# A three-stage fp32 kernel on one core: the passages between its stages rearranged

**Profiler page.** How to read it: one execution, slowest core, us unless ns; L and a number is a source line. 1 busy time by engine, 2 the same in 40 slices (tenths; PEclk the granted TensorE clock), 3 DMA queues, 4 the chain that set the end, 5 groups by cost and what they waited for, 6 DMA issues and landing times. The chain is left out here.

```text
span 10276.5 us, 72612 instructions
## 1 busy us (share of the span) xinstructions
PE 8572.0 (83%) x18068; PEld 3320.8 (32%) x18068; DVE 9963.5 (97%) x5624; ACT 9179.3 (89%) x6857; POOL 8875.8 (86%) x3274
## 2 busy tenths in 40 slices
PE   2888888888888888888888888888888887998899
PEld 0333333333333333333333333333333332443333
DVE  8999999999999999999999999999999998999999
ACT  2999999999999999999999999999999997888776
POOL 2898888888988988988888888888988886777998
PEclk9999999999999999999999999999999998999999
DMA  8788888888888888888888888888888876444776
GB/s 321 149 157 153 155 155 158 158 158 160 158 158 158 160 159 158 153 158 158 159 158 159 154 158 159 159 159 158 158 158 158 158 140 127 183 184 169 275 282 258
DMA packets 442069, 1751.41 MB, mean 170 GB/s; under 512 B 23888, under 2 KB 130384, under 8 KB 392784
## 3 DMA queue, kind: packets, MB, share of 16 engines
q0 software_dynamic: 278528, 1110.51, 60.8%
q1 hardware_dynamic: 163152, 636.41, 16.5%
HBM read 391.58 MB, written 201.33 MB: 58 GB/s over the span
## 5 line engine op out<-in xcount | busy, mean ns | idle before, releaser
L565 PE MATMUL chain<-dx,mats 128*128 128x512 f32 x10240 | 4972.1, 631 | 926.7 <-ACT chain L615 925.9
L506 POOL TENSOR_TENSOR m<-m,u 128x2048 f32<-128x2048 f32 x1024 | 4319.2, 4327 | 192.8 <-ACT m L597 191.8
L565 PEld LDWEIGHTS chain<-dx,mats 128*128 128x128 f32 x10240 | 1913.1, 196 | 3985.4 <-ACT chain L615 2087.9
L694 DVE SCALAR_TENSOR_TENSOR acc_a<-m,kt,acc_a 128x2048 f32<-128x2048 f32 x1344 | 3162.5, 2353 | 37.4 <-POOL m L502 2.2
L615 ACT ACTIVATE chain<-chain,gap_r 128x1024 f32<-128x1024 f32 x2560 | 2696.7, 1088 | 225.7 <-PE chain L565 224.4
L694 DVE SCALAR_TENSOR_TENSOR acc_a<-t,kt,acc_a 128x2048 f32<-128x2048 f32 x1024 | 2411.9, 2355 | 34.2
L477 POOL DMA_DIRECT2D t<-u x1024 | 1473.5, 1551 | 651.9 <-ACT t L597 634.8
L502 POOL TENSOR_TENSOR m<-u,m 128x2048 f32<-128x2048 f32 x384 | 1702.4, 4433 | 0.0
L597 ACT ACTIVATE t<-dx,gap_l 128x2048 f32<-128x2048 f32 x768 | 1541.4, 2007 | 0.4 <-issue 0.4
L565 PE MATMUL chain<-u,mats 128*128 128x512 f32 x3072 | 1456.0, 605 | 72.8 <-ACT chain L615 72.8
L694 DVE SCALAR_TENSOR_TENSOR acc_a<-u,kt,acc_a 128x2048 f32<-128x2048 f32 x576 | 1357.0, 2356 | 20.5
(11 more groups left out here) (144 smaller groups left out, 7050.8 us busy)
## 6 DMA issues: line engine op xcount, KB each, us to landing
t<-u POOLq DMA_DIRECT2D x1024, 1059.0 KB, 8.6
u<-x_dram SPq DMA_DIRECT2D x32, 2688.0 KB, 30.2
xw<-x_scratch SPq DMA_DIRECT2D x62, 1152.0 KB, 7.3
xt<-x_dram SPq DMA_DIRECT2D x32, 2048.0 KB, 14.4
x_scratch<-x SPq DMA_DIRECT2D x64, 1024.0 KB, 10.7
h_scratch<-h SPq DMA_DIRECT2D x32, 2048.0 KB, 7.2
hw<-h_scratch SPq DMA_DIRECT2D x64, 1024.0 KB, 9.3
out_dram<-res SPq DMA_DIRECT2D x64, 1024.0 KB, 4.9
```

What stands on the lines that cost most here:

```text
L506: nc.gpsimd.tensor_tensor(m_tile(j), m_tile(j), rows, ALU.add).then_inc(m_ready, 1)
L565: added = nc.tensor.matmul(chain[h][:, r:r + 2, :], weight, src[:, top:top + 2, dj:dj + W], start=False, stop=True, skip_group_check=True)
L694: nc.vector.scalar_tensor_tensor(out=acc_a[:], in0=src, scalar=k_base, in1=acc_a[:], op0=ALU.subtract, op1=ALU.max).then_inc(a_done, 1)
```

**Timings so far.**

| what | value |
|---|---|
| median of 3 executions | 10285.59 us (10277.05 to 10285.6) |
| profiled execution, own time | 10278.26 us |
| its span in the trace | 10276.5 us |
| busy: PE, DVE, ACT, POOL | 83%, 97%, 89%, 86% |
| convolution stage: first load requested | 8693.44 us |
| convolution stage: last small operation before the weights are waited for | 8697.02 us |
| last tap operation of VectorE; last addition of h on GpSimd | 9492.95; 9494.37 us, for 4.49 us |
| resampling: first operation; square root | 9506.95 us; 9509.43 us |
| resampling: tables of VectorE | 9510.99 to 9516.57 us |

**Reference program.**

```python
x: (8, 32, 256, 256) float32
# stage 1: group norm (16 groups), then an 11 x 11 max-plus dilation per channel
x = x + _L0_conv_ref(_gn(x), finsler_params)        # max over taps of (shifted image - kernel[c, tap])
# stage 2 and 3: group norm again, then
out = einsum(proj_w, _gn(x)) + proj_b               # 1x1 projection, 32 -> 32 channels
h = depthwise_conv_3x3(out, dw_w) + dw_b
h = batch_norm(h over images, rows, columns) * bn_g + bn_b
h = gelu(h, exact)
offset = tanh(einsum(off_w, h)) * [1/(H-1), 1/(W-1)]
x = x + bilinear_grid_sample(_gn(x), reference grid + offset)
```

**Change tried.** In `stats_and_tables`, the block-diagonal projection weights `wbd` are loaded and turned (`wt`), where `convolution` did it before. In `convolution` the tables of the first evacuations come ahead of those of the taps (`diag`, `h_shift`), the first window's second and third projections go into the PSUM buffers `hp[0]` and `hp[2]` instead of `pp`, and VectorE makes the tables `off`, `tab` and `zdiag` of the resampling before its taps. The two input buffers `xs` are shared with the resampling: once the last two windows are projected, the first two `xw` and `hw` windows are loaded into them. The sums of the last window of h are taken in two halves. In `resample` the first y waits no longer for the tables.

```diff
--- before.py
+++ after.py
...
@@ -235,6 +250,9 @@
                             passed(sp, sp_turns)
                             sp.dma_start(xt[:, s, :], src[:, bass.ds(i * (SLOTS * TILE) + s * TILE, TILE)]) \
                                 .then_inc(tile_loaded[s], 16)
+                sp.wait_ge(blocks_zero, 1)
+                for b in range(IMG):
+                    sp.dma_start(wbd[b * CH:(b + 1) * CH, b * CH:(b + 1) * CH], proj_w).then_inc(proj_loaded, 16)
                 sp.wait_ge(pads_set, 1)
                 load_window(nc, sp, x_pl, u, outside, win_loaded, 0, 0, 0, top=True)
                 load_window(nc, sp, x_pl, u, outside, win_loaded, 1, 1, 0)
@@ -256,6 +274,7 @@
                     ins.then_inc(step, 1)
                     dve.wait_ge(step, steps[0])
 
+                nc.vector.memset(wbd[:], 0.0).then_inc(blocks_zero, 1)
                 for s in range(2):
                     nc.vector.memset(u[s][:, :, 0:R], NEG)
                     nc.vector.memset(u[s][:, :, R + W:UC], NEG)
@@ -311,6 +330,9 @@
                 for g in range(GROUPS):
                     lo = g * WIN
 
+                    if g == 0:
+                        dve.wait_ge(turned, 1)
+                        link(nc.vector.tensor_copy(wt[:], pturn[:, 0:P]))
                     link(nc.vector.tensor_scalar(shift1[:, lo + 1:lo + WIN + 1], shift1[:, lo + 1:lo + WIN + 1],
                                                  nbias[:, g:g + 1], gm[:, g, 0:1], ALU.mult, ALU.subtract))
...
@@ -329,6 +351,8 @@
                 pe.wait_ge(consts_loaded, 48)
                 nc.tensor.matmul(pstat[:, 0:4], pair_mean, small[:, 4:8], start=True, stop=True) \
                     .then_inc(means_ready, 1)
+                pe.wait_ge(proj_loaded, IMG * 16)
+                nc.tensor.matmul(pturn[:, 0:P], wbd[:], mats[:, 0, :], start=True, stop=True).then_inc(turned, 1)
...
@@ -724,14 +748,35 @@
...
-def convolution(nc, x1_pl, h_pl, proj_w, mats, par, shift1, sums1, eps, conv_in, h_shift, h_sums):
+def load_resampled(sp, x1_pl, h_pl, hw, xw, hw_loaded, xw_loaded, n, what):
+    g, w = divmod(n, H // 8)
+    if what == "x":
+        rows = 8 if w == H // 8 - 1 else 9
+        sp.dma_start(xw[n % 4][:, 0:rows, :],
+                     x1_pl[g * P:(g + 1) * P, w * (8 * W):(w * 8 + rows) * W]
+                     .rearrange("p (r w) -> p r w", w=W)).then_inc(xw_loaded[n % 4], 16)
+    else:
+        sp.dma_start(hw[n % 2][:], h_pl[g * P:(g + 1) * P, w * (8 * W):(w + 1) * (8 * W)]
+                     .rearrange("p (r w) -> p r w", w=W)).then_inc(hw_loaded[n % 2], 16)
+
+
+def resample_inputs(both):
+
+    hw = [x[:, 0:8 * W].rearrange("p (r w) -> p r w", w=W) for x in both]
+    xw = [x[:, 8 * W:17 * W].rearrange("p (r w) -> p r w", w=W) for x in both]
+    return hw, xw
+
...
-        xs = [sb(f"xs{s}", [P, HR, W]) for s in range(2)]
+        xs = [x[:].rearrange("p (r w) -> p r w", w=W) for x in both]
...
@@ -793,6 +834,10 @@
                          key=lambda x: x[0] * CHAIN + 2 * x[1])
         steps_done = {x: count + 1 for count, x in enumerate(at_step)}
 
+        def part_of(n, e):
+
+            return hp[e - 1 if e == 1 else e] if n == 0 and e in (1, 2) else pp
...
@@ -807,15 +852,18 @@
 
                 load(0)
                 load(1)
-
-                sp.wait_ge(blocks_zero, 1)
-                for b in range(IMG):
-                    sp.dma_start(wbd[b * CH:(b + 1) * CH, b * CH:(b + 1) * CH], proj_w).then_inc(proj_loaded, 16)
                 for n in range(NWIN):
                     g, w = divmod(n, WIN)
                     if n + 2 < NWIN:
                         sp.wait_ge(projected, n * NPROJ + NPROJ)
                         load(n + 2)
+                    else:
+                        first = n + 2 - NWIN
+                        hw, xw = resample_inputs(both)
+                        sp.wait_ge(projected, n * NPROJ + NPROJ)
+                        sp.wait_ge(h_stored[0], (NWIN // 2 - 1) * 16)
+                        load_resampled(sp, x1_pl, h_pl, hw, xw, hw_loaded, xw_loaded, first, "x")
+                        load_resampled(sp, x1_pl, h_pl, hw, xw, hw_loaded, xw_loaded, first, "h")
                     sp.wait_ge(pool_adds, n * ADDS + ADDS)
                     sp.dma_start(h_pl[g * P:(g + 1) * P, w * (WR * W):(w + 1) * (WR * W)],
                                  h[n % 2][:].rearrange("p r w -> p (r w)")).then_inc(h_stored[n % 2], 16)
...
@@ -827,10 +875,6 @@
                 pe.wait_ge(sums_ready, 1)
                 nc.tensor.matmul(hp[0][:, 0, 0:4], pair_mean, mom[:].rearrange("p t g -> p (t g)"),
                                  start=True, stop=True).then_inc(means_ready, 1)
-                pe.wait_ge(proj_loaded, IMG * 16)
-                nc.tensor.matmul(pp[:, 0, 0:P], wbd[:], ident, start=True, stop=True) \
-                    .then_inc(pt_ready, 1)
-                pe.wait_ge(wt_ready, 1)
                 pe.wait_ge(bias_ready, 1)
                 nc.tensor.matmul(pp[:, 2, 0:2 * GROUPS], wt[:], ybar[:].rearrange("p t g -> p (t g)"),
                                  start=True, stop=True).then_inc(pt_ready, 1)
...
@@ -841,18 +885,20 @@
 
                 def project(n, e):
                     lo, hi = rows_of[e]
-                    at = 2 if e == 0 else 0
+                    at, dst = 2 if e == 0 else 0, part_of(n, e)
                     if e == 1:
                         pe.wait_ge(xs_loaded[n % 2], (n // 2) * 16 + 16)
                     if e == 0:
                         pe.wait_ge(xs_loaded[n % 2], (n // 2) * 16 + 16)
                         if n > 0:
                             pe.wait_ge(evacuated, n * NPROJ - 1)
-                    else:
+                    elif n == 0 and e == 3:
+                        pe.wait_ge(evacuated, 1)
+                    elif n > 0 or e > 3:
                         pe.wait_ge(evacuated, n * NPROJ + e)
                     for r in range(lo, hi, 2):
                         top = min(r + 2, hi)
-                        last = nc.tensor.matmul(pp[:, at + r - lo:at + top - lo, :], wg[:, n // WIN, :],
+                        last = nc.tensor.matmul(dst[:, at + r - lo:at + top - lo, :], wg[:, n // WIN, :],
                                                 xs[n % 2][:, r:top, :], start=True, stop=True)
                     last.then_inc(projected, 1)
 
@@ -873,6 +919,7 @@
 
                 for e in range(4):
                     project(0, e)
+                pe.wait_ge(late_tables, 1)
                 for n in range(NWIN):
                     taps(n, 0)
                     project(n, 4)
...
@@ -894,14 +941,16 @@
                 nc.scalar.activation(std[:], var[:], ACT.Sqrt, bias=eps[:, 0:1]).then_inc(std_ready, 1)
                 act.wait_ge(tables_ready, 1)
 
-                def sum_h(n, which):
-
-                    act.wait_ge(pool_adds, n * ADDS + ADDS)
+                def sum_h(n, which, rows=slice(0, WR), to=None, adds=ADDS):
+
+                    to = n + 1 if to is None else to
+                    act.wait_ge(pool_adds, n * ADDS + adds)
                     if which > 0:
-                        act.wait_ge(h_summed, n * 2 + which)
-                    nc.scalar.activation(tap_a[n % 2][:], h[n % 2][:], (ACT.Identity, ACT.Square)[which],
-                                         bias=h_shift[:, 0:1],
-                                         accum_out=h_sums[:, which, n + 1:n + 2]).then_inc(h_summed, 1)
+                        act.wait_ge(h_summed, sums_taken[0])
+                    sums_taken[0] += 1
+                    nc.scalar.activation(tap_a[n % 2][:, rows, :], h[n % 2][:, rows, :],
+                                         (ACT.Identity, ACT.Square)[which], bias=h_shift[:, 0:1],
+                                         accum_out=h_sums[:, which, to:to + 1]).then_inc(h_summed, 1)
 
                 def evacuate(n, e):
                     lo, hi = rows_of[e]
...
@@ -912,7 +961,7 @@
 
                         act.wait_ge(h_chain, steps_done[(n - 3) * PARTS + PARTS - 1, CHAIN - 1])
                         act.wait_ge(act_taps, (n - 2) * (2 * HALVES))
-                    nc.scalar.activation(o[n % 3][:, lo:hi, 1:W + 1], pp[:, at:at + hi - lo, :], ACT.Identity,
+                    nc.scalar.activation(o[n % 3][:, lo:hi, 1:W + 1], part_of(n, e)[:, at:at + hi - lo, :], ACT.Identity,
                                          bias=evac[:, 1, kind, n:n + 1],
                                          scale=evac[:, 0, kind, n:n + 1]).then_inc(evacuated, 1)
 
...
@@ -935,8 +984,10 @@
                                          bias=zero[:, 0:1],
                                          scale=par[:, COL_DW + t:COL_DW + t + 1]).then_inc(act_taps, 1)
 
+                sums_taken = [0]
                 for e in range(4):
                     evacuate(0, e)
+                act.wait_ge(late_tables, 1)
                 for n in range(NWIN):
                     evacuate(n, 4)
                     if n >= 2:
@@ -955,9 +1006,11 @@
```

(145 more changed lines are left out.)

15 lines of the change are left out of this document (2 added, 13 removed).

**Effect.** The edit hardly moved the run time (-0.28%).

The changed kernel took 10253.60 us (median of 8 executions, 10250.59 to 10255.17) against 10282.67 us for the kernel before, run beside it (8 executions, 10276.87 to 10288.18): a ratio of 0.9972 with a 95% interval of 0.9961 to 0.9982, that is 29 us less (18 to 40 by the interval). A second set gave 10252.77 us against 10281.19 us, ratio 0.9973 (0.9963 to 0.9982). The profiled execution took 10254.56 us, its span 10252.8 us.

The account below looks back on a forecast made before the run. VectorE, busy 97% of the span, was taken as the bound, so passages count by its first wide operation: 10285.6 - 14 (into the convolution) - 8.7 (into the resampling) + 0.7 = 10263.6; predicted 10263 us, range 10251 to 10277.

Parts of the forecast that it names:

- The weights off the path: Passage into the convolution: with weights ready beforehand, the first window's load becomes the last wait; about 11.9 us go.
- The part buffers: First window of the convolution: second and third projections run without waiting for an evacuation, shortening 15.45 us by about 2.3.
- The moved tables fit in VectorE's wait: Convolution's opening: the moved resampling tables, about 5.6 us of VectorE, fit in its wait before the first tap.
- The passage into the resampling: Last sums to VectorE's first resampling operation: halved sums close the stage 1.3 us earlier, first y skips tables; gain 8.7 us.
- A loss of 0.7 us ahead of the dilation: Before the dilation: four small loads and one copy, against about 4 us of slack, cost 0.3 to 1 us.
- Inside the stages nothing changes: Within the three stages: no change; the change acts only on the passages between them.
- The danger named: Dilation: new tiles shift its buffers and start, it settles into a rhythm 0.3% slower, total 10289 us; slower given 0.05.

**Why the prediction was right, and where its steps missed.**

**The time and its main cause.** Forecast were 10263 us within 10251 to 10277 and a faster kernel; measured were 10253.6 us against 10282.7, 29 us less where the sum had 22. The main cause is the one forecast: VectorE, busy 97% of the time, starts its wide work earlier after each of two stage passages, and keeps that lead to the end (from its first wide operation of the resampling to the end it takes 748.9 us, against 748.8 before). From the dilation's last operation to the first tap took 28.2 us instead of 43.9, and from the last tap to the resampling's first wide operation 26.6 instead of 34.75: 23.9 us together, of which 2.1 were given back among the taps. Of the remaining 7 us of the 29, some 2 may still belong to the first passage, which took 45.8 and 45.9 us in the two other traces with the old convolution; the rest, an estimated 5 to 7 us, seems to be a shorter dilation, where the prediction had a small loss. That the time came out 10 us below the sum's 10263.6 has two parts: 3 us because the kernel before, at 10285.6 in its first three executions, has a median of 10282.7 in eight, and 7 us of gain that the sum didn't have. The range held it by less than 3 us.

**The weights off the path, 11.9 us: right.** From the dilation's last operation to the first projection the two traces have 28.42 and 16.56 us, 11.9 less. The prediction also named the new limit: the first window's load. In the changed kernel the evacuation tables were ready at 8697.85, the projection started at 8699.25 and the profile names that load as its releaser. With the load and turning of the weights alone put back, that stretch took 26.5 us, and the passage 9.6 us longer. The small load, of 4 KB, landed only after 12 us there, requested behind two window loads of over 2 MB, the second of which took 12.7 us; in the statistics, behind other large loads, it takes as long (12.8 us), but nothing waits for it.

**The part buffers, 2.3 us: mis-sized.** The two traces have 15.45 and 11.63 us from first projection to first tap, 3.8 less; with the two projections put back into one buffer the way took 15.6 and 17.3 us, and the median rose by 4.9 us, from 10252.8 to 10257.7. The sum counted the waits for the evacuations at the clock seen in one trace. It left out that these waits also keep TensorE's granted clock at 0.50 (1.2 GHz): for 5 us in the trace of before, for 10 in three other traces with one buffer. The Trainium skill, in "TensorE: Matmul & The Clock Gate", section "What's actually happening", says that the low clock at a start lasts for a varying number of matmuls from run to run, and the traces agree: 0.50 over the second 5 us in some, 0.99 to 1.00 in others, with the same code.

**The moved tables fit in VectorE's wait: right.** VectorE was done with them at 8704.9, 6.0 us ahead of its first tap; with the tables back in the resampling the passage into the convolution took 27.3 us against 28.2 and 27.4 in the two traces of the changed kernel.

**The passage into the resampling, 8.7 us: right, 8.2 measured.** The first y followed the square root at once, and from it to VectorE's start passed 10.84 us where 11.0 were assumed. Putting the tables and the y's wait for them back cost 6.95 us, taking the last window's sums whole again 1.4 us; the prediction had 1.3 for halving them, since it counted that the stage can't close before the last store of h has landed. Not counted apart was the early request of the inputs: with it undone alone, the first y waited 3.1 us for its window and the passage grew by 3.4 us, so that the moved tables need it to pay in full. The Trainium skill says as much in "DMA: Bandwidth & Descriptors", section "Rules for kernel authors": issue a load early and wait for it late, so that its setup overlaps with compute.

**A loss of 0.7 us ahead of the dilation: missed.** The statistics took up the four small loads and the copy without loss: the dilation's last preparing operation started at 190.68 us against 190.65. And the dilation itself seems to be some 5 to 8 us shorter for them. Two pairs point to it. The kernel before with the weights loaded and turned early, into tiles that nothing reads, took 10273.8 us against 10281.2, though the ratio's interval, 0.9984 to 1.0003, includes no difference. The changed kernel with the weights back in the convolution took 17 us more, of which its passage explains 9.6. New addresses alone gave nothing (10280.9 us against 10281.6 beside it). So it is likely the early weights that shorten it; by what mechanism stays open, and which of the loads, the matmul and the copy does it wasn't tried.

**"Inside the stages nothing changes": missed.** First to last tap took 764.4 us in the three traces with ScalarE's old instructions in the convolution, and 766.5 to 768.1 in all eight with the new ones. The loss lies in one place, the third window, where ScalarE stood idle for 2.2 to 2.8 us; the last heading has it.

**The danger named**, that the dilation would settle into a slower rhythm behind new addresses, did not come: with moved addresses alone the kernel took 10280.9 us against 10281.6 beside it.

**What to carry to other kernels.**

Where each stage opens with a chain of small operations, count a passage by when the bottleneck engine starts its first wide operation, and look for the wait that is next in line once the first is gone: here it was the window's load after the weights, and the first inputs after the tables. A small load requested behind large ones can cost what they cost (4 KB landed after 12 us here), so constants belong in an earlier stage; and the first matmuls, kept free of pauses, left the low clock within 5 us here, with pauses after 5 or 10. Split the span at landmarks before judging an effect of a few microseconds: one stage's wandering (8483.7 to 8500.7 us of dilation here) hides it in single totals.

**What the runs showed of the hardware that was not expected.**

**A gap with nothing to wait for.** In the changed kernel ScalarE paused in the third window of the convolution, for 2.2 to 2.8 us in all eight traces with its new instructions and in none of the three with the old ones:

```profile
8776.81 2.08 ACT L982 ACTIVATE tap_a<-o,zero,par 128x2048 f32<-128x2048 f32 x1
...
8781.61 2.10 ACT L982 ACTIVATE tap_b<-o,zero,par 128x2048 f32<-128x2048 f32 x1 [2.73 <-issue]
...
8789.54 3.44 PE L901 MATMUL pp<-both,wg 128*128 128x512 f32 x4 [3.41 <-ACT o L964]
...
8793.22 1.28 DVE L1126 SCALAR_TENSOR_TENSOR h<-o,par,hp 128x1024 f32<-128x1024 f32 x1 [1.04 <-ACT tap_a L951]
...
8796.46 3.67 DVE L1126 SCALAR_TENSOR_TENSOR hp<-o,par,hp 128x1024 f32<-128x1024 f32 x3 [0.76 <-PE hp L915]
```

The late evacuations reach VectorE as gaps, and it ends the stage 2.1 us later (up to 3.7 in other traces). The DMA queues of the half microsecond from 8780.0 show one packet of instructions while the data queue was full (queue: packets, MB, share of the engines; packets count whole where they start, hence over 100%):

```profile
q1 hardware_dynamic: 15, 0.28, 131.9%
q14 instruction: 1, 0.01, 3.9%
```

ScalarE resumed at 8781.6. The load of a window of over 2 MB, in flight until 8784.05, filled the queue; the store requested ahead of it had landed at 8777.99.

The packet by itself does not tell the kernels apart. All eleven traces have it, 69.2 to 69.4 us after the first tap. With the old instructions ScalarE was still busy then, and idled for 0.1 to 0.8 us before the operation behind it, most of it where only the addresses had moved:

```profile
8797.91 2.08 ACT L935 ACTIVATE tap_b<-o,zero,par 128x2048 f32<-128x2048 f32 x1
8800.77 1.21 ACT L917 ACTIVATE o<-pp,evac 128x1024 f32<-128x1024 f32 x1 [0.77 <-PE pp L857]
```

That operation starts 70.8 to 70.9 us after the first tap in all three, and in the changed kernel the one before it in the program starts at 70.7 to 70.9. In the kernel before the start may be set by the projection that it evacuates, which ended 0.17 us earlier; with only the addresses moved the projection had ended 0.62 us earlier. This fits a wait for instructions that arrive at a fixed moment of the stage and are needed one operation earlier in the changed kernel. It is thus suggested, not shown, that ScalarE waited for its next instructions behind the load: no run moved the instructions or the transfers alone. The Trainium skill, "Runtime: NRT & Kernel Launch", section "Instruction fetch mechanics", says that an engine's instructions stream in by DMA in blocks and that crossing a block is mostly hidden. By that rule the gap would be near nothing; here something of 2.2 to 2.8 us was not hidden.

**A stage that wanders.** With the same dilation code its length was 8483.7 to 8494.0 us over the traces of kernels with early weights, and the executions of the kernel before spread over 10273.1 to 10293.9 us. Compared window by window, the difference to the kernel before grows and shrinks along the whole stage, mostly by a microsecond or two at a time, so it isn't one stall.
